# Repeated keys in two banks, masked by ScalarE and VectorE, with one of the four block transfers issued by GpSimd

## The chip, the cores and the metric

The kernel runs on one core of one Trainium2 chip. The metric is the device time of one execution in microseconds (us), here given as the median of several executions. Besides TensorE (PE), VectorE (DVE), ScalarE (ACT) and GpSimd (POOL), each with its own in-order stream of instructions, SyncE (SP) issues DMA transfers; the streams are tied together by semaphores only.

## The reference

A transformer block over 32 images of 64x64 with 3 channels. Cut to what matters:

```python
h = patches(x) @ W.T + b + pos_emb                  # 32 images x 16 tokens x 256 features
xn = layernorm(h) * ln1_w + ln1_b
q, k, v = xn @ Wq (16 heads of 16), xn @ Wk, xn @ Wv  # one head of keys and values for all
attn = softmax(q @ k.T / 4) @ v @ Wo                # over the 16 tokens of an image
for t in range(16): s = tanh(s @ A.T + xn[t] @ Wb); y[t] = s @ Wc + Dp * xn[t]
scores = h @ Wg + bg; m = top 4 of the 16 tokens by score
x2 = h + (attn + y) * m + h * skip_gate * (1 - m)
h = layernorm(h + x2 + gelu(layernorm(x2) @ W1 + b1) @ W2 + b2)
wq = ternary(weight)        # scale = mean |w| of a row; w > 0.5 scale -> +scale, < -0.5 scale -> -scale
out = layernorm(h + quantise(h @ hadamard) @ wq.T)
```

All is float32 (parts of the products are split in a high and a low half).

## The kernel before

The 512 rows (32 images x 16 tokens) are four tiles of 128 rows; features are two chunks of 128. Everything stays in the core's memories. The order of each engine's work is written out by hand in one function per engine, and each wait stands where it is in that order: what follows on the same engine waits too.

The middle part, from the first layer norm to the second, weaves three strands together.

- **The recurrence.** `scan_step(t)` on PE (L455, its products are L460, the next inputs L448), `turn(t)` on DVE (a transpose, L1031), `tanh_step(t)` on ACT (L824), for t = 1 to 15, one after another.
- **Attention.** `keys_and_values` (L480) and `queries` (L358, through the helper `product`). ACT copies the keys to `kv_cols` (L828). `repeat_keys` (L488) repeats them over the partitions with a product per tile into one bank, `bank[2]`. ACT multiplies that bank by the two columns of `mask_odd` into `k_rows` (L856, two instructions of 128x512). SP waits for both and issues four transfers `place_keys` (L299), 32 partitions and 128 KB each, which lay the keys out as a block diagonal in `blocks`. `scores(0)` and `scores(1)` (L500) need all four. The softmax is `shift_max`, `shift` (DVE, L1071, L1076), `exp_half` (ACT, L833) and `sums` (DVE, L1082). The values take the path L1126 (`v_masked`, DVE), `spread_values` (L508, PE), a copy to `v_sd` (ACT), and eight transfers of 32 KB on SP (L337), for which `attend` (L556) waits.
- **Gate and weights.** `gate_score` (DVE, L1065) and `scores_by_batch` (ACT, L862) feed the ranking on DVE (L1137 to L1145), whose mask goes back by `mask_by_row` (ACT, L868). `ternary_scales` (DVE, L1016 to L1019) releases four `ternary_part` on POOL (L1401) and a subtraction (L1447), whose result `ternary_transposes` (PE, L350) turns. `weights_hi` (ACT, L809) and POOL's `lo_part` (L1374) split the weights `w1`. `mix_states`, `mix_skip` (L582) and `mix_heads` (L591) add the recurrence's outputs and the heads in banks 2, 4 and 5.

PE's order in this stretch is: `keys_and_values`, `queries(0, 1)`, `repeat_keys`, `scan_step(4)`, `queries(1, 1)`, `spread_values`, `scan_step(5)`, `mix_states(0)`, `mix_skip(0)`, `scan_step(6)`, `mix_skip(2)`, `mix_skip(3)`, `scores(0)`, `ternary_transposes`, `scan_step(7)`, `scores(1)`, and so on. Behind the stretch come the second layer norm, the two feed-forward products, the Hadamard product and the ternary product.

Of the kernel before, what the change touches and what calls it, by code (L numbers as in the profile page):

```python
# [13 lines left out]
P = 128  # L14
B = 32
# [43 lines left out]
def vit_block(nc, x, tok_W, tok_b, tok_pos, Wg, bg, Wq, Wk, Wv, Wo, A, Wb, Wc, Dp, W1, b1, W2, b2,  # L59
              ln1_w, ln1_b, ln2_w, ln2_b, skip_gate, ffn_w, consts, row_sel, out):  # L60
    with ExitStack() as ctx:
# [100 lines left out]
        (hb2,), (gt, eq, junk) = carve(hb2_space, (NT, D)), carve(hb2_space, (T, T), (T, T), (D,))  # L162
# [72 lines left out]
        k_done, k_rows_ready, k_placed = sem("k_done"), sem("k_rows_ready"), sem("k_placed")  # L235
# [61 lines left out]
        def place_keys(queue, g):  # L297
            rows = slice(2 * g * HD, 2 * (g + 1) * HD)
            queue.dma_start(blocks[rows, 2 * g:2 * g + 2], k_rows[rows]).then_inc(k_placed, 16)  # L299

        @block.sync
        def _(sp):
# [27 lines left out]
            sp.wait_ge(k_rows_ready, 2)  # L330
            for g in range(HPC // 2):
                place_keys(sp, g)
# [15 lines left out]
        def _(pe):  # L348
# [120 lines left out]
            def queries(m, p):  # L469

                if p == 1:
                    pe.wait_ge(q_ready, m + 1)
                product(bank[6 + m][:, pair_cols(p)], [(wq_in[:, k, m * P:(m + 1) * P], None) for k in range(C)],
                        [(half_features(k, p), None) for k in range(C)]).then_inc(q_done, 1)
# [9 lines left out]
            def repeat_keys():  # L484

                pe.wait_ge(kv_ready, 1)
                for g in range(NT):
                    ins = nc.tensor.matmul(bank[2][:, tile_cols(g)], repeat[:, g], kv_cols[:], start=True, stop=True)  # L488
                ins.then_inc(k_done, 1)
                tr(bank[3][:, 0:P], kv_cols[:]).then_inc(v_done, 1)  # L490

            def scores(n):
# [3 lines left out]
                pe.wait_ge(k_placed, 16 * HPC // 2)  # L496
# [7 lines left out]

            def spread_values():
                pe.wait_ge(k_rows_ready, 2)
# [27 lines left out]
            queries(0, 1)  # L534
            pe.wait_ge(repeat_ready, 1)
            repeat_keys()
            scan_step(4)
            queries(1, 1)
            spread_values()
            scan_step(5)  # L540

# [24 lines left out]
            def mix_states(t, last=False):  # L566

                pe.wait_ge(state, TPT * (t + 1))
                pe.wait_ge(k_rows_ready, 2)
# [5 lines left out]

            def mix_skip(t):

                pe.wait_ge(skip_ready, C)
                for c in range(C):
                    tokens = xn[:, c].rearrange("q (b s) -> q s b", b=B)  # L580
                    for k in range(TPT):
                        nc.tensor.matmul(mix_dst(t)[B * k:B * k + B, c * P:(c + 1) * P], tokens[:, TPT * t + k], skip_diag[:, c],  # L582
                                         start=(t == 2 and c == 0), stop=False, skip_group_check=True)
# [924 lines left out]
```

## Time and profile before

| | us |
|---|---|
| median of 3 executions | 99.21 |
| lowest and highest | 98.37, 99.42 |
| the profiled execution | 99.36 |
| its span, first to last instruction | 97.6 |

The mean granted TensorE clock in the profiled execution is 0.986 of full speed. Between the span and the time of the same execution lie 1.76 us, before the first and behind the last instruction. All positions below are microseconds from the start of the span. PE is busy for most of it; where it waits, the column in brackets of the timeline names what released it.

### The profile page before, as it was taken

What the parts mean: (1) busy time and instruction counts of PE and PEld (TensorE: products, weight loads), DVE (VectorE), ACT (ScalarE), POOL (GpSimd) and SP (SyncE); (2) the same over time, 40 slices, a digit from 0 to 9 for tenths busy, and PEclk for the clock granted to TensorE, in tenths of its full rate; (3) what the DMA queues carried; (4) which work ended last, traced back from release to release, by engine and by line L of the source; (5) the groups of instructions that cost most, each with busy time, mean ns of one, the idle gap of its engine ahead of it and who ended that gap; (6) DMA issues with size and microseconds to landing.
All of it is one profiled execution on the core that took longest, in us unless ns stands there. A gap on an engine that the chain in (4) does not pass through costs nothing.

```text
span 97.6 us, 2980 instructions
## 1 busy us (share of the span) xinstructions
PE 84.3 (86%) x1209; PEld 72.2 (74%) x1209; DVE 65.6 (67%) x173; ACT 47.8 (49%) x115; POOL 47.0 (48%) x65
## 2 busy tenths in 40 slices
PE   4997999979999986997999999999999999886400
PEld 2376899878788565966979789989999999844200
DVE  4848985769569255795654889699548677577610
ACT  0096750041355831497769655992736932342300
POOL 7702329611603999409993497989203344000410
PEclk9999999999999999999999999999999999999995
DMA  1999977999940272100000000000000000210011
GB/s 31 388 322 337 291 164 164 270 365 368 302 149 3 59 156 64 43 24 0 7 0 7 0 3 0 7 0 0 0 0 0 7 0 5 58 48 0 0 51 56
DMA packets 9581, 9.15 MB, mean 94 GB/s; under 512 B 3552, under 2 KB 8544, under 8 KB 9568
## 3 DMA queue, kind: packets, MB, share of 16 engines
q1 hardware_dynamic: 8032, 7.52, 27.0%
q10 hardware_dynamic: 1536, 1.44, 5.0%
q8 instruction: 9, 0.15, 0.6%
q14 instruction: 4, 0.03, 0.1%
HBM read 7.65 MB, written 0.52 MB: 84 GB/s over the span
## 4 chain that ended last, share of the span: by engine, by line
PE 51%; DVE 15%; ACT 11%; ACTq 4%; issue 4%; POOL 4%; SPq 3%; DMA 3%; POOLq 1%; DVEq 0%
PE bank L358 30%; PE bank L350 8%; PE bank L448 3%; PE bank L460 3%; SPq L299 3%; DMA blocks<-k_rows 3%; ACTq L793 2%; PE bank L556 2%; POOL rstd L1379 2%; DVE early L1189 2%; ACT early_r L801 2%; DVE stats L1035 2%; ACTq L791 1%; DVE early_r L993 1%; ACT L295 1%
## 5 line engine op out<-in xcount | busy, mean ns | idle before, releaser
L358 PE MATMUL bank<-early_r 128*128 128x256 f32 x88 | 12.3, 287 | 0.6 <-DVE early_r L993 0.5
L358 PEld LDWEIGHTS bank<-early_r 128*128 128x128 f32 x88 | 11.0, 190 | 1.2 <-DVE early_r L993 0.8
L358 PE MATMUL bank<-late_r,w_hi 128*128 128x256 f32 x64 | 11.6, 286 | 0.0
L927 ACT ACTIVATE ff_space<-bank,b1c 128x256 f32<-128x256 f32 x16 | 8.0, 502 | 6.6 <-PE bank L358 6.6
L824 ACT ACTIVATE early<-turned_rows 128x64 f32<-128x64 f32 x16 | 4.1, 255 | 12.4 <-DVE turned_rows L1031 12.2
L358 PEld LDWEIGHTS bank<-late_r,w_hi 128*128 128x128 f32 x64 | 9.3, 189 | 0.1
L350 PE MATMUL bank<-cst,early 128*128 128x128 f32 x44 | 8.0, 296 | 1.5 <-DVE early L1263 1.3
L1379 POOL TENSOR_TENSOR rstd<-var,neg_half 128x2 f32<-128x2 f32 (+1 forms) x6 | 4.3, 710 | 8.5 <-DVE var L1045 5.2
L358 PE MATMUL bank<-w_hi,early_r 128*128 128x256 f32 x40 | 8.3, 286 | 0.0
L350 PEld LDWEIGHTS bank<-cst,early 128*128 128x128 f32 x44 | 5.3, 148 | 4.0 <-DVE early L1263 1.7
L1031 DVE STREAM_TRANSPOSE turned_rows<-bank 128x64 f32<-128x64 f32 x16 | 3.9, 245 | 6.2 <-PE bank L460 6.2
L993 DVE TENSOR_TENSOR early_r<-bank,early_r 128x512 fp32r<-128x512 f32 x10 | 6.6, 683 | 1.8 <-ACT early_r L801 1.7
L1374 POOL TENSOR_TENSOR w_lo<-ff_space,w_hi 128x256 fp32r<-128x256 f32 x8 | 5.8, 753 | 3.8 <-ACT w_hi L809 3.8
L460 PEld LDWEIGHTS bank<-AT,early 128*32 128x32 f32 x240 | 4.5, 109 | 3.8 <-ACT early L824 2.1
L1401 POOL TENSOR_SCALAR ternary_space<-fw_in,wsc 128x256 f32<-128x256 f32 x4 | 4.9, 1224 | 5.0 <-DVE wsc L1019 5.0
L460 PE MATMUL bank<-AT,early 128*32 128x64 f32 x240 | 6.4, 223 | 0.7 <-ACT early L824 0.6
L358 PEld LDWEIGHTS bank<-w_hi,early_r 128*128 128x128 f32 x40 | 6.4, 190 | 0.0
L358 PE MATMUL bank<-late_r,w_lo 128*128 128x256 f32 x32 | 6.4, 280 | 0.0
L448 PE MATMUL bank<-proj_in,xn_space 128*32 128x64 f32 x256 | 6.3, 229 | 0.0
L1408 POOL TENSOR_TENSOR w_lo<-ff_space,w_hi 128x256 fp32r<-128x256 f32 x8 | 6.0, 790 | 0.5 <-DVE early L1189 0.5
L1384 POOL TENSOR_TENSOR rstd<-var,neg_half 128x1 f32<-128x1 f32 x3 | 1.7, 550 | 9.6 <-DVE var L1296 8.1
L413 PE MATMUL bank<-k_rows 128*128 128x512 f32 x6 | 4.9, 948 | 1.4 <-DVE k_rows L995 1.4
(154 smaller groups left out, 222.3 us busy)
## 6 DMA issues: line engine op xcount, KB each, us to landing
ff_space<-in_L_attn_W_dram SPq DMA_DIRECT2D x2, 1024.0 KB, 8.9
early<-in_x_dram SPq DMA_DIRECT2D x3, 512.0 KB, 7.2
early<-in_L_tok_W_dram ACTq DMA_DIRECT2D x3, 256.0 KB, 3.3
x<-in_L_tok_pos_emb_dram ACTq DMA_DIRECT2D x4, 128.0 KB, 8.7
blocks<-k_rows SPq DMA_DIRECT2D x4, 128.0 KB, 2.7
out_dram<-early SPq DMA_DIRECT2D x4, 128.0 KB
cst<-in_consts_dram SPq DMA_DIRECT2D x1, 456.0 KB, 4.8
a_in<-in_L_attn_A_dram SPq DMA_DIRECT2D x1, 256.0 KB, 9.8
```

The source lines that it names most:

```text
L350: return nc.tensor.transpose(dst, src, ident if identity is None else identity)
L358: ins = nc.tensor.matmul(dst, lhs[i][a], rhs[i][b], start=first and n == 0, stop=last and n == len(passes) - 1, skip_group_check=check)
L413: nc.tensor.matmul(bank[3][:, :], warm[:, 0:P], warm, start=True, stop=True)
L448: ins = nc.tensor.matmul(scan_cols(t)[32 * g:32 * g + 32], state_in, scan_weights(wb_in, k, g), start=(t < 2 and k == 0), stop=(t == 0 and ...
L460: ins = nc.tensor.matmul(scan_cols(t)[32 * g:32 * g + 32], hid[:, k, (t - 1) * B:t * B], scan_weights(AT, k, g), start=False, stop=(k == C ...
L824: nc.scalar.activation(hid[:, :, t * B:(t + 1) * B], turned_rows[:, t % 2], ACT.Tanh).then_inc(state, 1)
L927: ins = nc.scalar.activation(dst, bank[j % 4][:, (j // 4) * D:(j // 4 + 1) * D], ACT.Gelu, bias=b1c[:, j:j + 1])
L993: return nc.vector.tensor_tensor(dst, full, hi.bitcast(F32), ALU.subtract)
L1374: nc.gpsimd.tensor_tensor(lo, full, hi.bitcast(F32), ALU.subtract).then_inc(done, 1)
L1379: nc.gpsimd.tensor_tensor(rstd[:, t:t + n], var[:, t:t + n], neg_half[:, 0:n], ALU.pow).then_inc(done, 1)
L1401: return step(nc.gpsimd.tensor_scalar(dst[:, a], fw_in[:, a], wsc[:, threshold, a:a + 1], wsc[:, 0, a:a + 1], compare, ALU.mult))
L1408: nc.gpsimd.tensor_tensor(w2_lo[:, i], w2_in[:, i], w2_hi[:, i].bitcast(F32), ALU.subtract).then_inc(w2_lo_ready, 1)
```

## The change

`repeat_keys` writes tiles 0 and 1 to `bank[2]` and tiles 2 and 3 to `bank[4]`, with a semaphore step per tile. ACT masks the first half (two instructions of 128x256) once two tiles are there, DVE the second half (two of 128x256) once four are. SP issues three of the four transfers of keys; POOL issues the fourth, behind its first `ternary_part`, for which it waits for both halves. On PE only the first chunk of `queries(0, 1)` stands ahead of `repeat_keys`, the second behind it; `mix_skip(2)` moves ahead of `scan_step(5)`, and `spread_values` behind it. On DVE `ternary_scales` moves ahead of `gate_score(2)` and `gate_score(3)`, which move behind `turn(4)`; `c_rows` moves from ahead of `turn(10)` to behind `turn(11)`. On ACT `scaled_queries(0, 1)` moves behind the masks, `scaled_queries(1, 1)` ahead of `scores_by_batch`, the copy to `v_sd` behind `tanh_step(5)`, both parts of `w1` ahead by one step or two, and `mask_by_row` behind `tanh_step(9)`, so that neither it nor a part of `w1` stands between `tanh_step(8)` and `exp_half(1)`.

The diff, without the lines that only declare semaphores and without `mix_skip`, whose text is moved unchanged to where it is needed earlier:

```diff
-        (hb2,), (gt, eq, junk) = carve(hb2_space, (NT, D)), carve(hb2_space, (T, T), (T, T), (D,))
+        (hb2,), (gt, eq), (junk,) = carve(hb2_space, (NT, D)), carve(hb2_space, (T, T), (T, T)), carve(hb2_space, (D,))
...
-        def place_keys(queue, g):
+        def repeated_keys(half):
+            return bank[(2, 4)[half]][:, 0:R // 2]
+
+        def place_keys(queue, g, done):
             rows = slice(2 * g * HD, 2 * (g + 1) * HD)
-            queue.dma_start(blocks[rows, 2 * g:2 * g + 2], k_rows[rows]).then_inc(k_placed, 16)
+            queue.dma_start(blocks[rows, 2 * g:2 * g + 2], k_rows[rows]).then_inc(done, 16)
...
-            sp.wait_ge(k_rows_ready, 2)
-            for g in range(HPC // 2):
-                place_keys(sp, g)
+            sp.wait_ge(k_rows_act, 2)
+            sp.wait_ge(k_rows_dve, 2)
+            for g in range(3):
+                place_keys(sp, g, k_placed)
...
-            def queries(m, p):
+            def queries(m, p, chunks=range(C)):
...
-                product(bank[6 + m][:, pair_cols(p)], [(wq_in[:, k, m * P:(m + 1) * P], None) for k in range(C)],
-                        [(half_features(k, p), None) for k in range(C)]).then_inc(q_done, 1)
+                for k in chunks:
+                    ins = nc.tensor.matmul(bank[6 + m][:, pair_cols(p)], wq_in[:, k, m * P:(m + 1) * P], half_features(k, p),
+                                           start=(k == 0), stop=(k == C - 1), skip_group_check=True)
+                if chunks[-1] == C - 1:
+                    ins.then_inc(q_done, 1)
...
                 for g in range(NT):
-                    ins = nc.tensor.matmul(bank[2][:, tile_cols(g)], repeat[:, g], kv_cols[:], start=True, stop=True)
-                ins.then_inc(k_done, 1)
+                    nc.tensor.matmul(repeated_keys(g // 2)[:, tile_cols(g % 2)], repeat[:, g], kv_cols[:],
+                                     start=True, stop=True).then_inc(k_done, 1)
...
-                pe.wait_ge(k_placed, 16 * HPC // 2)
+                pe.wait_ge(k_placed, 48)
+                pe.wait_ge(k_placed_pool, 16)
...
             def spread_values():
-                pe.wait_ge(k_rows_ready, 2)
                 pe.wait_ge(vm_ready, 1)
...
-            queries(0, 1)
+            queries(0, 1, range(0, 1))
             pe.wait_ge(repeat_ready, 1)
             repeat_keys()
+            queries(0, 1, range(1, C))
             scan_step(4)
             queries(1, 1)
+            mix_skip(2)
+            scan_step(5)
             spread_values()
-            scan_step(5)
...
             scan_step(6)
-            mix_skip(2)
             mix_skip(3)
...
+            act.wait_ge(mask_odd_ready, 1)
+            act.wait_ge(k_done, 2)
+            for odd in range(2):
+                nc.scalar.activation(k_rows[:, odd, 0:R // 2], repeated_keys(0), ACT.Copy,
+                                     scale=mask_odd[:, odd:odd + 1]).then_inc(k_rows_act, 1)
             scaled_queries(0, 1)
-            act.wait_ge(k_done, 1)
-            act.wait_ge(mask_odd_ready, 1)
-            for odd in range(2):
-                nc.scalar.activation(k_rows[:, odd], bank[2][:, :], ACT.Copy,
-                                     scale=mask_odd[:, odd:odd + 1]).then_inc(k_rows_ready, 1)
...
             tanh_step(4)
+            scaled_queries(1, 1)
             scores_by_batch()
-            scaled_queries(1, 1)
+            tanh_step(5)
             copy_after(vsd_done, 1, v_sd[:].rearrange("p n d -> p (n d)"), bank[3][:, :], vsd_ready)
-            tanh_step(5)
+            weights_hi(ld_w1, 32, [(w1_hi[:, 0], w1_in[:, 0])], w1_hi_ready)
             tanh_step(6)
-            weights_hi(ld_w1, 32, [(w1_hi[:, 0], w1_in[:, 0])], w1_hi_ready)
+            weights_hi(ld_w1, 32, [(w1_hi[:, 1], w1_in[:, 1])], w1_hi_ready)
             tanh_step(7)
...
             tanh_step(8)
-            mask_by_row()
-            weights_hi(ld_w1, 32, [(w1_hi[:, 1], w1_in[:, 1])], w1_hi_ready)
...
             exp_half(1)
             tanh_step(9)
+            mask_by_row()
...
-            n_gate = gate_score(2, n_gate)
-            n_gate = gate_score(3, n_gate)
-            after(n_gate)
-            nc.vector.tensor_scalar(sc_rows[:, :], sc_rows[:, :], bg_col[:, 0:1], None, ALU.add).then_inc(score_ready, 1)
-
             ternary_scales()
+            dve.wait_ge(mask_odd_ready, 1)
+            dve.wait_ge(k_done, NT)
+            for odd in range(2):
+                nc.vector.tensor_scalar(k_rows[:, odd, R // 2:], repeated_keys(1), mask_odd[:, odd:odd + 1], None,
+                                        ALU.mult).then_inc(k_rows_dve, 1)
...
             turn(4)
+            n_gate = gate_score(2, n_gate)
+            n_gate = gate_score(3, n_gate)
+            after(n_gate)
+            nc.vector.tensor_scalar(sc_rows[:, :], sc_rows[:, :], bg_col[:, 0:1], None, ALU.add).then_inc(score_ready, 1)
...
             n_sum0 = sums(0)
+            turn(10)
+            n_sum1 = sums(1)
+
+            turn(11)
             dve.wait_ge(mask_rows_ready, 1)
             after(n_gates)
             nc.vector.tensor_scalar(c_rows[:, :], m_rows[:, :], gate[:, 0:1], gate[:, 1:2],
                                     ALU.mult, ALU.add).then_inc(mask_ready, 1)
-            turn(10)
-            n_sum1 = sums(1)
-
-            turn(11)
...
             pool.wait_ge(wsc_ready, 1)
-            for a in range(C):
+            ternary_part(wpos, 0, 1, ALU.is_gt)
+            pool.wait_ge(zeros_dve, 2)
+            pool.wait_ge(zeros_pool, 2)
+            pool.wait_ge(k_rows_act, 2)
+            pool.wait_ge(k_rows_dve, 2)
+            place_keys(pool, 3, k_placed_pool)
+            ternary_part(wneg, 0, 2, ALU.is_lt)
+            for a in range(1, C):
                 ternary_part(wpos, a, 1, ALU.is_gt)
                 n_tern = ternary_part(wneg, a, 2, ALU.is_lt)
```

`mix_states` waits for `k_rows_act` and `k_rows_dve` where it waited for `k_rows_ready`.

## Rows read from the trace of the kernel before

**Rows 1.** The page: busy time, share of the span and instructions of each engine.

```profile
PE 84.3 (86%) x1209; PEld 72.2 (74%) x1209; DVE 65.6 (67%) x173; ACT 47.8 (49%) x115; POOL 47.0 (48%) x65
```

**Rows 2.** The chain that ended last, in order of time: start us, us, what.

```profile
30.64 1.27 ACT k_rows L856 x2
...
32.00 0.64 SPq L299
...
32.68 1.52 SPq L299
...
34.24 0.59 SPq L299
...
34.87 2.47 DMA blocks<-k_rows
```

**Rows 3.** Timeline of PE: start us, us, line, tiles, count [idle before, releaser].

```profile
28.58 1.13 PE L358 MATMUL bank<-xn_space,proj_in 128*128 128x256 f32 x4
29.54 1.05 PE L488 MATMUL bank<-kv_cols,repeat 128*128 128x128 f32 x8
...
30.64 0.43 PE L460 MATMUL bank<-AT,early 128*32 128x64 f32 x16
...
31.96 1.11 PE L508 MATMUL bank<-hb_space,cst 128*128 128x512 f32 x2
...
35.14 1.06 PE L582 MATMUL bank<-early,xn_space 128*32 128x128 f32 x32
37.48 1.08 PE L500 MATMUL bank<-blocks,early 128*32 128x128 f32 x32 [1.27 <-DMA blocks<-k_rows]
...
39.08 0.43 PE L460 MATMUL bank<-AT,early 128*32 128x64 f32 x16
...
44.44 0.43 PE L460 MATMUL bank<-AT,early 128*32 128x64 f32 x16 [0.60 <-ACT early L824]
```

**Rows 4.** Timeline of DVE, columns as in rows 3.

```profile
28.43 0.41 DVE L1065 SCALAR_TENSOR_TENSOR hb_space<-h,wg_row 128x256 f32<-128x256 f32 x1
...
29.56 0.68 DVE L1016 TENSOR_REDUCE wsc<-fw_in 128x2 f32<-128x512 f32 x1
...
30.81 0.69 DVE L1126 TENSOR_TENSOR hb_space<-bank,cst 128x512 f32<-128x512 f32 x1
...
35.57 0.37 DVE L1141 TENSOR_TENSOR hb_space<-hb_space,cst 32x256 f32<-32x256 f32 x1
35.98 1.38 DVE L1142 TENSOR_TENSOR hb_space<-hb_space 32x256 f32<-32x256 f32 x1
```

**Rows 5.** Groups of DVE instructions by line and form: line, tiles, count | busy us, mean ns.

```profile
L1195 DVE TENSOR_SCALAR xn_space<-bank,ln2w,ln2b 128x256 f32<-128x256 f32 x2 | 1.1, 533 | 0.0
```

**Rows 6.** Timeline of POOL, columns as in rows 3.

```profile
30.82 4.85 POOL L1401 TENSOR_SCALAR ternary_space<-fw_in,wsc 128x256 f32<-128x256 f32 x4 [4.96 <-DVE wsc L1019]
35.76 1.32 POOL L1447 TENSOR_TENSOR fw_in<-ternary_space 128x512 f32<-128x512 f32 x1
```

**Rows 7.** Timeline of ACT, columns as in rows 3.

```profile
28.70 0.27 ACT L828 COPY kv_cols<-bank 128x128 f32<-128x128 f32 x1
...
33.79 0.26 ACT L824 ACTIVATE early<-turned_rows 128x64 f32<-128x64 f32 x1
...
41.84 0.80 ACT L868 COPY m_rows<-m_bt 32x4 f32<-32x4 f32 x4
42.66 1.05 ACT L809 CAST w_hi<-ff_space 128x1024 fp32r<-128x1024 f32 x1
43.62 0.62 ACT L833 ACTIVATE early<-early 128x512 f32<-128x512 f32 x1
```

**Rows 8.** DMA issues by line: count, KB of each, median us from issue to landing.

```profile
proj_in<-in_L_attn_Wb_dram SPq DMA_DIRECT2D x1, 256.0 KB, 10.4
...
late_r<-v_sd SPq DMA_DIRECT2D x8, 32.0 KB, 2.3
```

**Rows 9.** Timeline of the DMA queue of SP: start us, us, line, tiles, count.

```profile
35.51 5.74 SPq L337 DMA_DIRECT2D late_r<-v_sd  x8
```

More of the change, by code:

```diff
@@ L234, in vit_block @@
         repeat_ready = sem("repeat_ready")
-        k_done, k_rows_ready, k_placed = sem("k_done"), sem("k_rows_ready"), sem("k_placed")
+        k_done, k_rows_act, k_rows_dve, k_placed = sem("k_done"), sem("k_rows_act"), sem("k_rows_dve"), sem("k_placed")
+        k_placed_pool = sem("k_placed_pool")
         vsd_done, vsd_ready, v_placed = sem("vsd_done"), sem("vsd_ready"), sem("v_placed")
@@ L503, in scores, with mix_skip @@
                 ins.then_inc(s_done, 1)
+            def mix_skip(t):
+                pe.wait_ge(skip_ready, C)
+                for c in range(C):
+                    tokens = xn[:, c].rearrange("q (b s) -> q s b", b=B)
+                    for k in range(TPT):
+                        nc.tensor.matmul(mix_dst(t)[B * k:B * k + B, c * P:(c + 1) * P], tokens[:, TPT * t + k], skip_diag[:, c],
+                                         start=(t == 2 and c == 0), stop=False, skip_group_check=True)
             def spread_values():
-                pe.wait_ge(k_rows_ready, 2)
                 pe.wait_ge(vm_ready, 1)
@@ L568, in mix_states @@
                 pe.wait_ge(state, TPT * (t + 1))
-                pe.wait_ge(k_rows_ready, 2)
+                pe.wait_ge(k_rows_act, 2)
+                pe.wait_ge(k_rows_dve, 2)
                 pe.wait_ge(ld_wc, 16)
@@ L574, in mix_states @@
                     ins.then_inc(y_done, 1)
[L576 to L583, printed above, removed]
             def mix_heads(t, last=True):
```

## The prediction

> **What bounds the kernel now.** I read the page first. PE is busy for 86% of the span [rows 1] and of the other engines none for more than 67%, so a gain has to come out of PE's idle time or out of its work. The change removes no work of PE: it splits `queries(0, 1)` in two and moves `mix_skip(2)` and `spread_values`. So I looked for PE's waits next, in its timeline. Between 28 and 51 us PE is idle twice for long: 1.27 us before `scores(0)` at 37.48, released by the transfers of keys, and 0.60 us before `scan_step(10)` at 44.44, released by ACT [rows 3]. Everything else in that stretch follows without a gap worth naming. These two add up to 1.87 us, and that is about the most the change can win here, because PE would then be the bound all the way.
>
> The chain that ended last tells how the first wait comes about. The two masks on ACT take 30.64 to 31.91; then SP issues four transfers one behind another, starting at 32.00, 32.68, 34.24 and 34.87, and the fourth lands 2.47 us after its issue begins, at 37.34 [rows 2]. The second issue alone took 1.52 us where the others took about 0.6. The second wait lies on ACT: behind `tanh_step(8)` stand `mask_by_row` (0.80 us), then half of `w1` (1.05 us), and only then `exp_half(1)` at 43.62, behind which `tanh_step(9)` waits, and so `scan_step(10)` [rows 7].
>
> **The change, part by part.**
>
> *Keys, up to the masks.* With one chunk of `queries(0, 1)` ahead of it instead of two, `repeat_keys` starts half of 29.54 - 28.58 = 0.96 us earlier, at 29.06 [rows 3]. Its input, the keys copied by ACT, is there by then: the copy runs from 28.70 to 28.97 [rows 7]. The eight matmuls end 1.05 us later at 30.11, the first four of them at about 29.66 [rows 3]. ACT starts at 29.7 with two instructions of half the old size; 1.27 us for both of before [rows 2] becomes some 0.85 at most, so ACT is done by 30.55. DVE starts when all four tiles are there, at 30.15. The trace has no mask on DVE; its nearest row is a tensor_scalar of 128x256 out of a PSUM bank, 0.53 us [rows 5], and the two overlap a little, so 0.8 to 1.07 us; I take 0.95 and have both halves at 31.1 instead of 31.9. DVE must be free for that: `ternary_scales` took from 29.56 to 30.71, and moved into the place of the gate scores at 28.43 it ends at about 29.6 [rows 4]. It is done half a microsecond before DVE is wanted.
>
> *Transfers.* SP now issues three. If the slow second issue comes again, the third starts 34.24 - 32.00 = 2.24 us behind the first, which starts at 31.2, and lands 2.47 later: 31.2 + 2.24 + 2.47 = 35.9. If it doesn't, about 35.0. That is 1.4 us or more ahead of 37.34, of which 0.8 comes from the masks and 0.63 from the issue that is gone [rows 2].
>
> *The transfer from GpSimd.* No DMA is issued by POOL in this trace. Its landing is bounded from below by the 2.47 us from issue that the same transfer took on SP [rows 2], and from above by the slowest landing of an SP load, 10.4 us while the queues were full [rows 8]. I take 3 to 4 us, near the row of the same transfer, since the DMA engines have little else to do at that time. From 31.1 it lands at about 35. What it costs POOL's own stream lies between 0.59, an SP issue, and 1.52, the slow one [rows 2]; I take 1.0. The Trainium skill speaks against this part: SBUF — State Buffer, in "SBUF: two separate sides", says that a DMA issued from the GpSimd queue has its descriptors generated on GpSimd's own cores and starves while a VectorE instruction holds the port that both share; DMA: Bandwidth & Descriptors, "SWDGE vs HWDGE vs iDMA", says that transfers issued by SP and ACT never touch that path. What the trace shows of the two engines in each other's way is one instruction: DVE's addition at 35.98 took 1.38 us beside 0.37 for its neighbour of the same size, and it ended just after POOL's subtraction, 35.76 to 37.08 [rows 4, 6]. That is the other direction, so the rule stays open here.
>
> *What PE does meanwhile.* Its work from 28.58 to the end of `mix_skip(3)` is the same, in another order, and it was unbroken before, ending at 35.14 + 1.06 = 36.20 [rows 3]. I went through its new waits. `scan_step(4)` stays at 30.64. `mix_skip(2)` fills 31.96 to 32.5. `scan_step(5)` at 32.5 wants `tanh_step(4)`, which waits for `turn(4)` on DVE behind the masks and `v_masked` (0.69 us [rows 4]), so 31.1 + 0.6 + 0.25 + 0.25 = 32.2: just in time. `spread_values` at 32.85 finds `v_masked` ready since 31.75. `scan_step(6)` at about 35.5 wants `tanh_step(5)`, which ACT now starts behind `scores_by_batch`: the gate scores take 29.56 - 28.43 = 1.13 us [rows 4] behind `turn(4)`, so until 33.0, the four copies 0.8 more, and the tanh starts at 33.8, as it did before at 33.79 [rows 7]. So PE still reaches `scores(0)` at 36.2, the keys are there at 35.9, and the scores start at 36.2 to 36.3 instead of 37.48. **First gain: 1.2 us.** The cover is thin: 0.3 us. A landing later than 36.1 costs one for one.
>
> *Ternary weights.* `ternary_transposes` on PE stands behind `scores(0)` and would want its input at about 37.3. POOL starts 1.1 us earlier, at 29.65; one part of 4.85 / 4 = 1.21 us ends at 30.9, the transfer is issued from 31.1 to 32.1, three more parts take 3.64 and the subtraction 1.32 [rows 6]: 37.1. An issue of 1.0 us costs nothing, one of 1.52 costs 0.3 us, and what is behind POOL's wait, three parts and the subtraction, follows it.
>
> *Softmax and recurrence behind the scores.* `scan_step(7)` moves from 39.08 to 37.8 [rows 3]. DVE finishes the ranking at about 38.0 (its addition meets POOL's subtraction as before), so `turn(7)` runs at 38.3. From there the old intervals give `exp_half(0)` at 39.9 and the second shift done at 41.35. With neither the mask nor `w1` in the way, `exp_half(1)` starts then and not at 43.62, and `tanh_step(9)` at about 42.0. PE gets to `scan_step(10)` at 44.44 - 0.60 - 1.25 = 42.6. So the wait of 0.60 us goes. **Second gain: 0.6 us.** What was in the way has cover where it now stands: `mask_by_row` runs 42.2 to 43.0, and the copy of the first transposed probabilities behind it delays `tanh_step(10)` to 43.7, when PE needs it at 43.8. That is the next thing to be late, by nothing or by 0.2 us. Half of `w1` on ACT at 34.5 and the other at 36.3 fall into idle time of ACT; POOL gets them sooner. `c_rows` ready at 44.6 is in time for the gated rows at 45.2.
>
> *Values.* The copy to `v_sd` moves from 33.1 to about 34.0, because `spread_values` is later and `tanh_step(5)` ahead of it. SP's eight issues took 5.74 us from 35.51 [rows 9], behind the keys; now they start at 34.6, end at 40.4 and the last, issued 0.6 before that, lands 2.3 us later [rows 8] at about 42, when `attend(0)` wants it at 44.3. Nothing.
>
> *Behind the stretch.* From `scan_step(13)` on, the chain goes back and forth between PE, DVE, ACT and POOL with no fixed time in it, so a gain carried past 51 us arrives at the end. `base` and `w2` parts on POOL start as much earlier as their inputs.
>
> **The sum.** 1.2 + 0.6 = 1.8, less 0.15 for `tanh_step(10)` and small waits that move in: 1.65 us. The span of 97.6 becomes 95.95; with the 1.76 us outside it, 97.7, beside 99.36 for the profiled execution. The median shown is 0.15 below that one, so 99.21 - 1.65 = 97.56, which I give as 97.6.
>
> **The rivals.**
>
> *The ternary weights or the recurrence take the place of one wait.* If POOL is held at the transfer, `ternary_transposes` waits. DVE's instructions up to the end of the gate scores run until 33.0; a POOL held until then gives the subtraction's end at 33.0 + 3.64 + 1.32 = 38.0, 0.7 us after PE wants it. 97.6 + 0.7 = 98.3. This is also where the shared-port rule of the skill, named above, would put the time. For it: margins of 0.2 us throughout, POOL saturated from 30.8 to 40. Against it: most of DVE's work there reads PSUM. A second wait of that size (the mask's copies before `tanh_step(10)`) gives the same figure.
>
> *The fourth transfer is hidden, but nothing is gained.* Setting up transfers from a third engine could cost at the ends of the program, outside the span. There is no row for it; the lower bound is nothing, the upper one I take as the 1.76 us that lie there now, once more: 97.6 + 1.76 = 99.4. Against it: SP and ACT issue within the first microsecond of the span without visible preparation.
>
> *Slower: the transfer from GpSimd lands late.* Until 36.1 it costs nothing (5 us from issue). Beyond it, one for one, and it undoes both gains at 38.0, 6.9 us from issue. The slow rows show that 8 to 10 us occur [rows 8]. At 8.7 us the scores start at 39.9, 2.4 us later than before, less the 0.6 of the second gain: 99.2 + 1.8 = 101.0. Against it: those rows come from a time of full queues, and at 31 us these are nearly empty.
>
> *The first gain alone.* If exp_half(1) turns out not to hold the recurrence, 0.6 stays: 98.2, taken together with the first rival.
>
> **How the numbers follow.** The forecast has 0.53, at 97.6 with its own range 96.9 to 98.1. One wait replaced has 0.22 at 98.2 to 98.3, the cost at the ends 0.11 at 99.4, the late transfer 0.14 at 101.0. A measurement of this kernel can tell about 1%, so faster is below 98.2 and slower above 100.2. Faster takes the forecast and 0.08 of the first rival, 0.61; same takes the rest of it and the ends, 0.25; slower 0.14. The range of 8 in 10 takes in the forecast, the first rival and part of the third case: 96.9 to 99.2.
>
> **What the profile after would show.** The masks end near 31.1 and SP's first issue follows at once; three key transfers on SP's queue; PE's row of L500 starts at 36.2 with no idle time or little; `exp_half(1)` starts near 41.4; `scan_step(10)` near 42.6 with no wait on ACT. Wrong would be: a wait of PE before the scores that is released by the transfer from POOL, a wait before `ternary_transposes` released by POOL, a DVE mask of clearly over 0.55 us each, or a span that falls by 1.7 us while the time doesn't.

## The result and the profile after

The changed kernel was timed beside the kernel before in three comparisons:

| comparison | before, median us | changed, median us | ratio | 95% interval |
|---|---|---|---|---|
| the result | 99.66 | 99.31 | 0.9928 | 0.9900 to 0.9956 |
| second | 100.02 | 99.05 | 0.9897 | 0.9859 to 0.9935 |
| third | 99.41 | 98.65 | 0.9966 | 0.9934 to 0.9998 |

The medians are of all executions, while the ratio leaves out those over 1.5% slower than the fastest of their kernel, so it isn't the quotient of the medians. By the ratios the changed kernel is faster, by 0.3 to 1.0 us, 0.7 us on the mean of the three, and none of the intervals reaches 1. I forecast 1.65 us, and 97.6 us with a range of 96.9 to 99.2. On the 99.21 us that the forecast starts from, the ratio 0.9928 makes 98.5 us: in the range, but less than half of the gain, and above the 98.2 us below which the prediction speaks of faster.

Positions in one execution can't be held against those in another as they stand: in these traces the stretch begins anywhere from 27.2 to 30.2 us, for the most part because the loads ahead of it land at different times (DVE's wait for its first part of `in_x_dram` is 0.16 us in the first trace of the kernel before and 2.88 us in the longest case). So from here on a position with a plus is counted from K, the start of the products of `keys_and_values` (L480 before, L488 in the changed kernel). For the trace of [rows 3] K is 28.00, one row ahead of the first shown there:

```profile
28.00 0.64 PE L480 MATMUL bank<-xn_space,wkv_in 128*32 128x128 f32 x16
```

The last column, the end of the span after K, leaves the jitter ahead of it out.

| trace | K | scores(0) | ternary_transposes | scan_step(10) | mix_heads | end |
|---|---|---|---|---|---|---|
| before, the one ahead of the prediction | 28.00 | +9.48 | +10.49 | +16.44 | +23.34 | +69.60 |
| before, second | 27.81 | +9.25 | +10.26 | +16.21 | +23.13 | +69.69 |
| before, third | 29.61 | +8.45 | +9.46 | +15.42 | +22.34 | +68.59 |
| changed, first | 27.27 | +9.13 | +10.24 | +15.95 | +22.91 | +69.33 |
| changed, second | 29.36 | +8.04 | +10.02 | +15.30 | +22.20 | +68.64 |
| changed, third | 28.53 | +8.04 | +10.03 | +15.29 | +22.20 | +68.47 |

The page of the third trace, beside [rows 1]:

```profile
PE 84.7 (87%) x1209; PEld 72.3 (75%) x1209; DVE 66.5 (69%) x175; ACT 47.7 (49%) x115; POOL 47.6 (49%) x66
```

PE is no less the bound than before, and its work is the same. The wait before the scores is gone in all three traces of the changed kernel, and the wait for ACT before `scan_step(10)` too. In two of the three a new one has come. The third trace's timeline of PE (columns as in rows 3):

```profile
28.53 0.64 PE L488 MATMUL bank<-xn_space,wkv_in 128*32 128x128 f32 x16
...
36.57 1.07 PE L509 MATMUL bank<-blocks,early 128*32 128x128 f32 x32
38.56 0.66 PE L355 MATMUL bank<-cst,fw_in 128*128 128x128 f32 x4 [0.92 <-POOL fw_in L1468]
...
43.82 0.43 PE L465 MATMUL bank<-AT,early 128*32 128x64 f32 x16
```

The first of these rows is K. `scores(0)` follows the work ahead of it with no bracket where [rows 3] had 1.27 us, and the matmuls after it, `ternary_transposes`, wait 0.92 us for POOL's subtraction (L1468, the same as L1447 before). `scan_step(10)` at 43.82 has no bracket either.

The chain that ended last tells where the subtraction's lateness comes from (the same trace; start us, us, what):

```profile
31.28 0.49 DVE k_rows L1132
31.77 0.02 issue
31.79 0.04 POOLq L1461
31.84 0.58 issue
32.41 0.74 POOL blocks L303
33.15 0.07 issue
33.22 3.85 POOL ternary_space L1415 x3
37.06 0.07 issue
37.14 1.38 POOL fw_in L1468
38.51 0.04 issue
38.56 0.66 PE bank L355 x4
```

It no longer runs through SP and the landing of the keys [rows 2] but through POOL (POOLq is POOL's sequencer; "issue" is time in which an engine waits for nothing that the profile shows): the last mask ends at 31.77, POOL's wait is released, then nothing that the profile can name for 0.58 us, then 0.74 us of transfer issue, then the remaining three parts and the subtraction.

POOL's own timeline in the same trace, beside [rows 6]:

```profile
30.22 1.23 POOL L1415 TENSOR_SCALAR ternary_space<-fw_in,wsc 128x256 f32<-128x256 f32 x1 [3.83 <-DVE wsc L1029]
32.41 0.74 POOL L303 DMA_DIRECT2D blocks<-k_rows  x1 [0.97 <-DVE k_rows L1132]
33.22 3.84 POOL L1415 TENSOR_SCALAR ternary_space<-fw_in,wsc 128x256 f32<-128x256 f32 x3
37.14 1.37 POOL L1468 TENSOR_TENSOR fw_in<-ternary_space 128x512 f32<-128x512 f32 x1
```

The first part ends at 31.45 and the next starts at 33.22: from the one to the other POOL does nothing but wait for and issue the transfer, 1.77 us. The landings of the keys, from the DMA issues of this trace (count, KB, median us):

```profile
blocks<-k_rows SPq DMA_DIRECT2D x3, 128.0 KB, 2.8
blocks<-k_rows POOLq DMA_DIRECT2D x1, 128.0 KB, 2.9
```

POOL's lands at 32.41 + 2.9 = 35.3, when PE wants it at 36.57. SP's third issue starts at 33.51 and lands 2.8 us later, at 36.3: 0.3 us before PE wants it.

The first trace of the changed kernel went another way. PE lost 0.79 us inside `scan_step(4)`, with nothing in the profile that it waited for, and then the ranking on DVE met POOL's subtraction and came late:

```profile
31.08 0.41 PE L465 MATMUL bank<-AT,early 128*32 128x64 f32 x11 [0.79 <-issue]
```

```profile
36.38 1.35 DVE L1155 TENSOR_TENSOR hb_space<-hb_space,cst 32x256 f32<-32x256 f32 x1
37.76 0.83 DVE L1156 TENSOR_TENSOR hb_space<-hb_space 32x256 f32<-32x256 f32 x1
38.63 0.41 DVE L1158 TENSOR_REDUCE rank<-hb_space 32x16 f32<-32x256 f32 x1
39.08 0.16 DVE L1159 TENSOR_SCALAR m_bt<-rank 32x16 f32<-32x16 f32 x1
39.16 0.25 DVE L1041 STREAM_TRANSPOSE turned_rows<-bank 128x64 f32<-128x64 f32 x1
```

`scan_step(7)` had ended at 38.53, and `turn(7)` (the last row) starts only at 39.16. From this trace alone two stories could be told, the ranking and the gap, and neither of them is GpSimd's transfer. The experiments began with them.

### The profile page after: what moved, and what is told of

Same layout as the page of the kernel before. It is cut to its first block, busy times and chain, and to the rows that moved or that the text cites. A ratio compares the mean times of both kernels' runs of the same rounds, so it can differ in the third digit from the quotient of the medians.

```text
span 96.6 us, 2989 instructions
## 1 busy us (share of the span) xinstructions
PE 84.7 (88%) x1209; PEld 72.2 (75%) x1209; DVE 66.5 (69%) x175; ACT 47.9 (50%) x115; POOL 48.6 (50%) x66
## 3 DMA queue, kind: packets, MB, share of 16 engines
q10 hardware_dynamic: 1536, 1.44, 5.4%
## 4 chain that ended last, share of the span: by engine, by line
PE 61%; DVE 15%; ACT 7%; issue 4%; ACTq 4%; POOL 3%; POOLq 1%; DVEq 0%
PE bank L363 31%; PE bank L355 9%; PE bank L465 4%; PE bank L479 4%; PE bank L453 3%; ACTq L803 2%; PE bank L575 2%; PE bank L520 2%; DVE early L1203 2%; ACT early_r L811 2%; ACTq L801 2%; DVE early_r L1003 1%; DVE hb_space L1155 1%; ACT L296 1%; PE bank L602 1%
## 5 line engine op out<-in xcount | busy, mean ns | idle before, releaser
L1415 POOL TENSOR_SCALAR ternary_space<-fw_in,wsc 128x256 f32<-128x256 f32 x4 | 5.4, 1344 | 3.9 <-DVE wsc L1029 3.8
```

Of the source, the lines that this page charges most:

```text
L1415: return step(nc.gpsimd.tensor_scalar(dst[:, a], fw_in[:, a], wsc[:, threshold, a:a + 1], wsc[:, 0, a:a + 1], compare, ALU.mult))
```

## The experiments

**Which wait is the changed kernel's own?** First the changed kernel again, unchanged.

> The changed kernel once more, for a second trace. Theory A: what holds the recurrence is the ranking on VectorE (L1155 to L1159), which meets GpSimd's subtraction and w1 splits; it shows again as a first addition or product of well over 1 us and a turn(7) that starts 0.5 us or more after scan_step(7) has ended. Theory B: the loss is the gap of 0.79 us inside scan_step(4) on PE, released by nothing that the profile shows; if it belongs to the kernel it stands at the same matmul again, if it belongs to the one execution it is gone. Ratio 0.99 to 0.996 by both.

Ratio 0.9897 (0.9859 to 0.9935). Both stories fall with this trace: the gap in `scan_step(4)` is gone, and the ranking is done 1.1 us before `turn(7)` is wanted.

```profile
38.67 0.68 DVE L1159 TENSOR_SCALAR m_bt<-rank 32x16 f32<-32x16 f32 x1
40.47 0.25 DVE L1041 STREAM_TRANSPOSE turned_rows<-bank 128x64 f32<-128x64 f32 x1 [1.11 <-PE bank L465]
```

DVE waits for PE, and PE waits for POOL, 0.93 us before `ternary_transposes`.

**The ranking.** The two operations that break ties between equal scores are left out; the rest is the changed kernel.

```diff
             turn(6)
             after(n)
-            after(step(nc.vector.tensor_tensor(eq[:], eq[:], earlier[0:B].rearrange("b (t s) -> b t s", s=T), ALU.mult)))
-            n = step(nc.vector.tensor_tensor(gt[:], gt[:], eq[:], ALU.add))
-            after(n)
             after(step(nc.vector.tensor_reduce(rank[:, :], gt[:], AX.X, ALU.add)))
```

> The changed kernel without the product with earlier and the addition (the two operations that break ties between equal scores are left out). They take 0.4 us each when nothing holds them and 1.35 and 0.83 us in the trace. Theory A (the ranking holds turn(7) and with it the softmax): turn(7) starts as soon as scan_step(7) ends, 0.6 to 0.8 us sooner, and the time falls by 0.5 to 0.8 us against the changed kernel, a ratio near 0.985 to the kernel before. Theory B (the gap on PE alone is the loss): no change beyond 0.1 us.

Ratio 0.9873 (0.9820 to 0.9926), within the interval of the changed kernel beside it. In its trace PE waits 0.76 us for POOL again and `mix_heads` starts at +22.13 (changed: +22.20). The ranking costs nothing as long as POOL holds PE up.

**GpSimd's transfer taken away.**

```diff
-            for g in range(3):
+            for g in range(4):
                 place_keys(sp, g, k_placed)
...
-                pe.wait_ge(k_placed, 48)
-                pe.wait_ge(k_placed_pool, 16)
+                pe.wait_ge(k_placed, 64)
...
             ternary_part(wpos, 0, 1, ALU.is_gt)
-            pool.wait_ge(zeros_dve, 2)
-            pool.wait_ge(zeros_pool, 2)
-            pool.wait_ge(k_rows_act, 2)
-            pool.wait_ge(k_rows_dve, 2)
-            place_keys(pool, 3, k_placed_pool)
             ternary_part(wneg, 0, 2, ALU.is_lt)
```

> The changed kernel with all four transfers of keys on SP and none on GpSimd. Theory A (PE reaches the scores 1 us or more after the keys have landed): no effect beyond 0.2%, the fourth transfer lands about 0.6 us later, still ahead of scores(0), GpSimd starts its subtraction 0.8 us sooner and the ranking on VectorE meets it all the same. Rival (the prediction's margin of 0.3 us): the fourth landing ends PE's wait again and the time rises by 0.3 to 0.9 us.

> All four transfers of keys on SP again, to narrow the interval. Theory (GpSimd's transfer delays the ternary weights, for which PE waits 0.9 us): ratio to the kernel before 0.980 to 0.988, PE without a wait from the keys' products to the heads. Rival (the better figure of the first time was chance): ratio 0.988 to 0.994, as the changed kernel has it.

> All four transfers on SP, a third time, on the same chip as the changed kernel. Theory: 0.004 to 0.009 below the changed kernel's ratio, scan_step(10) 14.3 to 15.0 us after the keys' products begin, no wait for GpSimd. Rival: the two kernels agree within 0.2%.

Ratios 0.9835 (0.9773 to 0.9896), 0.9881 (0.9796 to 0.9966) and 0.9835 (0.9787 to 0.9883). Each is below that of the changed kernel on its chip where there was one: 0.9897 (0.9859 to 0.9935) beside the first, where the intervals overlap, and 0.9966 (0.9934 to 0.9998) beside the last, where they don't meet. The last pair was expected 0.004 to 0.009 apart, with 0.989 to 0.995 for the changed kernel; it is 0.0131 apart, so the size of the gain is less certain than its sign. What I had expected of the first by theory A, no effect beyond 0.2%, was wrong: I had looked at the keys' landing and not at the ternary weights. The traces:

| all four on SP | scores(0) | ternary_transposes | scan_step(10) | mix_heads | end |
|---|---|---|---|---|---|
| first | +8.05 | +9.03 | +14.32 | +21.22 | +67.63 |
| second | +8.73 | +9.74 | +15.02 | +21.94 | +68.52 |
| third | +8.22 | +9.23 | +14.52 | +21.42 | +67.72 |

In none of the three does PE wait for POOL. In the second it waits 0.17 us for the keys before the scores, behind a second issue of 1.51 us on SP, and has lost 0.34 us inside `scan_step(4)` before that. POOL in the first of them:

```profile
31.85 4.92 POOL L1414 TENSOR_SCALAR ternary_space<-fw_in,wsc 128x256 f32<-128x256 f32 x4 [3.82 <-DVE wsc L1028]
36.85 1.54 POOL L1462 TENSOR_TENSOR fw_in<-ternary_space 128x512 f32<-128x512 f32 x1
```

The subtraction ends at 38.39, which is +8.22, 0.8 us before PE asks for it. The Trainium skill has the rule for this, in DMA: Bandwidth & Descriptors, "Issuing engines are not separate DMA queues": transfers from several engines end up on the same DMA engines, and spreading them saves only the time that a sequencer spends on issuing. These runs agree as far as they go: the fourth transfer saved SP one issue, 0.63 us, and that was behind PE's own work. What the issue cost POOL was not behind it.

**Twice the dose.** Two transfers on POOL, two on SP.

```diff
-            for g in range(3):
+            for g in range(2):
                 place_keys(sp, g, k_placed)
...
+            place_keys(pool, 2, k_placed_pool)
             place_keys(pool, 3, k_placed_pool)
```

> The changed kernel with two transfers on GpSimd and two on SP. Theory (each transfer issued by GpSimd holds up the ternary weights): the second adds 0.75 to 0.85 us, ternary_transposes waits 1.6 to 1.8 us for GpSimd's subtraction instead of 0.93, the ratio rises by 0.007 to 0.009 to about 0.998. Rival (the wait for the key rows is what costs GpSimd, not the issue): less than 0.3 us more.

Ratio 1.0020 (0.9949 to 1.0092), where about 0.998 was expected. The wait before `ternary_transposes` is 1.67 us, as the theory had it:

```profile
38.91 0.66 PE L355 MATMUL bank<-cst,fw_in 128*128 128x128 f32 x4 [1.67 <-POOL fw_in L1469]
```

The second transfer adds 0.51 us of issue to POOL, and the three parts behind take 4.33 us instead of 3.84. The issue is shorter than the 0.75 to 0.85 us expected of it; the slower parts, which I did not expect, make up for it.

**The second gain by itself, three ways.** ScalarE's order put back in the changed kernel, put back in the one with all four on SP, and changed alone in the kernel before. The edit, here in the direction of the first two:

```diff
             tanh_step(6)
-            weights_hi(ld_w1, 32, [(w1_hi[:, 1], w1_in[:, 1])], w1_hi_ready)
...
             tanh_step(8)
+            mask_by_row()
+            weights_hi(ld_w1, 32, [(w1_hi[:, 1], w1_in[:, 1])], w1_hi_ready)
...
             exp_half(1)
             tanh_step(9)
-            mask_by_row()
```

In the kernel before, `c_rows` goes behind `turn(11)` with it.

> The changed kernel with mask_by_row and the second half of w1 put back between tanh_step(8) and exp_half(1) on ScalarE. Theory: this is where most of what was gained came from; exp_half(1) starts 1.1 us later than in the changed kernel, scan_step(10) waits for ScalarE, and the time rises by 0.9 to 1.2 us, to a ratio of 1.00 to 1.005. Rival (the reorder on ScalarE is hidden by the ranking): less than 0.3 us.

> All four transfers on SP, and mask_by_row and the second half of w1 back between tanh_step(8) and exp_half(1). This leaves the first gain (the wait before the scores) alone. Theory: ScalarE ends its 1.85 us of work there later than VectorE's second shift, PE waits 1.0 to 1.3 us before scan_step(10), the ratio is 0.010 to 0.013 above that of the run with all four on SP and ScalarE's order changed. Rival: PE's wait before scan_step(10) stays 0.6 us as in the kernel before, and the ratio rises by 0.006.

> The kernel before with nothing but ScalarE's reorder around exp_half(1): mask_by_row behind tanh_step(9), the second half of w1 ahead of tanh_step(7), c_rows behind turn(11) on VectorE. Theory (the second gain as predicted): the wait of 0.60 us before scan_step(10) goes, ratio 0.992 to 0.996. Rival (the softmax's own chain holds that step anyway): no wait goes and the ratio is 0.998 to 1.002.

Ratios 0.9953 (0.9915 to 0.9991), 0.9925 (0.9880 to 0.9969) and 0.9946 (0.9900 to 0.9992). The wait before `scan_step(10)` comes back at 0.60 and 0.61 us in the first two:

```profile
45.34 0.43 PE L465 MATMUL bank<-AT,early 128*32 128x64 f32 x16 [0.60 <-ACT early L834]
```

and is gone in the third. `scan_step(10)` moves by +15.98 - 15.30 = 0.68 us in the first. I had expected 0.9 to 1.3 us in the first two, because `exp_half(1)` moves by 1.0 us (+15.15 against +14.15); 0.3 us of that is PE's own slack. The 0.6 us of the prediction were right in all three traces. The times agree, but say less: 0.0056 and 0.0044 of the ratio lost against the kernels with the new order (0.9897 and 0.9881), with intervals that overlap, and 0.0054 gained against the kernel before, with an interval just clear of 1.

**The first gain: is the wait of 1.27 us always there?** `b_act` told something else too. Up to the scores it is the kernel before, and yet PE waited there 0.28 us:

```profile
38.23 1.08 PE L500 MATMUL bank<-blocks,early 128*32 128x128 f32 x32 [0.28 <-DMA blocks<-k_rows]
```

So the kernel before was traced twice more.

> The kernel before once more, for a second trace. Theory: the wait of 1.27 us before scores(0) that the prediction counts on belongs to executions in which SP's second issue of keys takes 1.5 us, and that happens when a 16 KB code transfer (queue q8) runs at the same moment; where the issue takes 0.6 us, PE waits 0.25 to 0.35 us. Rival: the wait is 1.2 us or more in every execution of the kernel before, and 0.28 us in the kernel with ScalarE's reorder came from that reorder.

> The kernel before a third time, for a third trace. Theory and rival as for the second: wait before scores(0) of 0.25 to 0.35 us with a second issue of 0.6 us, of 1.2 to 1.3 us with one of 1.5 us, and the long issue only beside a code transfer.

The waits before the scores are 1.03 and 0.23 us, so the small one doesn't come from ScalarE's reorder. In the two traces, PE's timeline, one row of each:

```profile
37.06 1.08 PE L500 MATMUL bank<-blocks,early 128*32 128x128 f32 x32 [1.03 <-DMA blocks<-k_rows]
```

```profile
38.06 1.08 PE L500 MATMUL bank<-blocks,early 128*32 128x128 f32 x32 [0.23 <-DMA blocks<-k_rows]
```

What differs is one issue of keys on SP, here the second. In the second trace (the first two issues, then the third with the fourth behind it):

```profile
31.81 0.63 SPq L299 DMA_DIRECT2D blocks<-k_rows  x1
32.49 1.37 SPq L299 DMA_DIRECT2D blocks<-k_rows  x1
33.90 0.59 SPq L299 DMA_DIRECT2D blocks<-k_rows  x1
34.53 0.59 SPq L299 DMA_DIRECT2D blocks<-k_rows  x1
```

In the third all four take 0.6 us, from 33.61. The long issue goes with a 16 KB transfer of code (queue q8) at about the same moment. Over the 16 traces of this study, with the time at which the code transfer runs:

| trace | first issue starts | longest issue behind it, us | code transfer at |
|---|---|---|---|
| before, first and second | 32.00, 31.81 | 1.52, 1.37 | 32.7, 32.5 |
| without the tie break; all on SP, second | 31.71, 31.79 | 1.53, 1.51 | 32.3, 32.6 |
| two on GpSimd; all on SP with ScalarE's order back | 31.31, 31.54 | 1.12, 1.05 | 31.5, 31.5 |
| changed, third; all on SP, third | 31.85, 31.60 | 0.95, 0.97 | 32.1, 31.9 |
| the two last experiments below | 31.83, 30.52 | 0.96, 0.93 | 32.1, 31.3 |
| before, third; before with ScalarE's reorder | 33.61, 33.74 | 0.6 | 32.1, 32.3 |
| changed, second; all on SP, first; ScalarE's order back | 32.67, 33.48, 32.67 | 0.6 | 31.8, 32.7, 31.8 |
| changed, first | 30.59 | 0.6 | 32.5 |

It is the second issue that is long in nine of the ten, and the third (at 31.82) in the last experiment. All ten have the code transfer during the first two issues or within 0.1 us of them, at the start of the long issue or up to 0.7 us before it; the six others have it 0.78 us or more before the first issue, or behind the last. It is a coincidence seen 16 times out of 16, not a cause that an experiment has switched on and off.

**Why does a transfer hold GpSimd for 1.77 us?** 0.32 us of it is the wait for the last mask, 0.73 the issue, 0.07 the way to the next part. The other 0.65 us lie between the mask's end and the start of the issue, in every trace of the changed kernel, and in every one `v_masked` runs on DVE in that time and ends 0.05 us before the issue starts. That could be a port that DVE holds.

```diff
+            turn(4)
             dve.wait_ge(ld_cst, 16)
             dve.wait_ge(v_done, 1)
...
                                     ALU.mult).then_inc(vm_ready, 1)
-            turn(4)
```

> The changed kernel with v_masked behind turn(4) on VectorE instead of right behind the masks. In every trace of the changed kernel GpSimd's transfer begins 0.65 us after the last mask has ended, and v_masked, which runs in that time, ends 0.04 us before it. Theory P (a port that VectorE holds keeps GpSimd from starting): with turn(4) there instead, the transfer begins 0.1 to 0.2 us after the last mask, the ternary weights are ready 0.45 us sooner, the ratio falls by 0.004. Theory L (a fixed latency between the semaphore and a transfer of GpSimd): it begins 0.65 us after the last mask again, and nothing changes beyond 0.1 us.

DVE and POOL in its trace:

```profile
30.86 0.88 DVE L1132 TENSOR_SCALAR k_rows<-bank,mask_odd 128x256 f32<-128x256 f32 x2 [0.78 <-PE bank L496]
31.73 0.25 DVE L1041 STREAM_TRANSPOSE turned_rows<-bank 128x64 f32<-128x64 f32 x1
31.90 0.65 DVE L1137 TENSOR_TENSOR hb_space<-bank,cst 128x512 f32<-128x512 f32 x1
```

```profile
32.39 0.73 POOL L303 DMA_DIRECT2D blocks<-k_rows  x1 [0.97 <-DVE k_rows L1132]
```

The mask ends at 31.74, the issue starts at 32.39: 0.65 us again, and it starts in the middle of `v_masked`, which ends at 32.55. Ratio 0.9917 (0.9852 to 0.9982), PE's wait 0.93 us as before. Theory P falls; the latency does not hang on `v_masked`. DVE was not idle in that time either, but none of its instructions ends where the issue starts.

The other test puts the transfer one part later, where nothing is left to wait for:

```diff
             ternary_part(wpos, 0, 1, ALU.is_gt)
+            ternary_part(wneg, 0, 2, ALU.is_lt)
             pool.wait_ge(zeros_dve, 2)
...
             place_keys(pool, 3, k_placed_pool)
-            ternary_part(wneg, 0, 2, ALU.is_lt)
```

> The changed kernel with GpSimd's transfer behind its second ternary_part instead of its first. The rows are ready by then, so GpSimd has nothing to wait for. Theory (the stay of 1.77 us at the transfer is 0.32 us of waiting for the rows, 0.65 us of latency or port, 0.73 us of issue): the stay falls to 0.8 us if the 0.65 us hang on a wait or on VectorE, to 1.45 us if they are paid by any transfer; the wait before ternary_transposes falls from 0.92 to 0 or to 0.6 us. The fourth part of the keys lands about 8.0 us after the keys' products begin, when PE wants it at 8.05, so up to 0.3 us may come back there. Ratio 0.003 to 0.008 below the changed kernel's.

```profile
28.88 2.44 POOL L1415 TENSOR_SCALAR ternary_space<-fw_in,wsc 128x256 f32<-128x256 f32 x2 [3.82 <-DVE wsc L1029]
31.27 0.75 POOL L303 DMA_DIRECT2D blocks<-k_rows  x1
32.07 2.47 POOL L1415 TENSOR_SCALAR ternary_space<-fw_in,wsc 128x256 f32<-128x256 f32 x2
34.63 1.30 POOL L1468 TENSOR_TENSOR fw_in<-ternary_space 128x512 f32<-128x512 f32 x1
```

Where its semaphores are there already, the transfer follows the part ahead of it with no gap, and the stay is 0.80 us instead of 1.77. The last mask ended at 30.43 here, 0.84 us before the issue starts, so this trace doesn't tell whether the 0.65 us are not spent at all or pass behind the second part; a transfer behind an event less than 0.65 us old was not tried. The subtraction ends at 35.93, +8.73, and PE does not wait for it: `ternary_transposes` at +9.38, `mix_heads` at +21.55, the end at +67.90. Ratio 0.9790 (0.9674 to 0.9905). This version and the one with all four on SP are clearly faster than the kernel before. Beside it on the chip stood not the changed kernel itself but the one with `v_masked` moved, at 0.9917, and its interval overlaps with this one's, which rests on four executions; for the one with all four on SP the third comparison is clear. Which of the two is the better one is not told.

## Why the prediction was wrong

**The steps that held.** The masks: both halves were to be ready at 31.1, which is +3.1; in the third trace DVE's end at 31.77 - 28.53 = +3.2, and its two masks took 0.88 us together, with 0.95 taken. PE's new waits: in the second and third trace none of those I went through came, and PE reached the scores at +8.04 where 36.2 - 28.0 = +8.2 was forecast. The transfers: SP's last landed at +7.8 in the third trace, with 35.9 - 28.0 = +7.9 forecast, 0.3 us ahead of PE, as thin as the prediction had it; in the second it was 0.5 us ahead. GpSimd's was 1.3 and 1.0 us ahead. The second gain, 0.6 us: right in the three traces that tested it. The values: no wait. DVE's ranking, which was to end at 38.0, was in time except in the first trace, behind the gap on PE.

**The step that failed first: the ternary weights, "An issue of 1.0 us costs nothing".** I had POOL's stay as 1.0 us from the last mask, and the subtraction's end at 31.1 + 1.0 + 3.64 + 1.32 = 37.06, which is +9.06. It came at 38.51 - 28.53 = +9.98. The difference of 0.92 us has these terms: from the last mask to the next part 1.45 us instead of 1.0, because the 0.65 us between the mask's end and the issue had no term in the sum; the mask itself 0.14 later; the three parts 3.84 instead of 3.64; the subtraction 1.37 instead of 1.32; a gap between them of 0.08. On the other side PE asked for it at +9.09 and +9.11 in the second and third trace and not at 37.3 - 28.0 = +9.3, so the forecast's margin of 0.2 us was gone as well. What was to be nothing was a wait of 0.92 us. Taken away, it gave 0.0062 and 0.0131 of the ratio back in the two comparisons on one chip; doubled, it put the wait at 1.67. The mechanism stood there as the first rival, with 0.7 us and 0.22; that I gave it a fifth of the chance although my own margin was 0.2 us and the latency of the issue had no row was the error of judgement. The sum with this term, 1.65 - 0.92, is 0.73 us, close to the 0.7 us measured; but that agreement is partly luck, as the next point shows.

**The second: the first gain of 1.2 us was read from one execution.** [rows 2] has an issue of 1.52 us, and I asked of the changed kernel only whether it would come again. It does not come every time in the kernel before either: its wait before the scores was 1.27, 1.03 and 0.23 us in three traces, and 0.28 in the fourth with the same instructions up to there. Against the third trace the changed kernel gains 8.45 - 8.04 = 0.41 us at the scores, gains 0.59 at `scan_step(10)` and loses 0.92 at the ternary weights: +15.42 to +15.29. Against the first trace the same balance is 1.44 + 0.60 - 0.93 = 1.1, and `scan_step(10)` moved from +16.44 to +15.29. The mean over the traces is 16.02 before and 15.51 after, 0.5 us, beside 0.7 us in the times. So part of what the change does is to make the scores independent of how SP's issues fall, and its gain differs with that. With three transfers or four on SP the keys come before PE in every trace but one (0.17 us). So it is the earlier masks, ready at +3.2 where they were at 31.91 - 28.00 = +3.9, and not the fourth transfer, that did it. What of this is the two banks and the two engines, and what the chunk of `queries` moved behind, was not taken apart.

**The rivals.** The first was right in kind and in size at its one place (0.7 us forecast, 0.92 measured). The cost at the ends of the program did not show: the third trace has 98.81 us of time and 97.0 of span, 1.8 us outside it, as in the kernel before. (One execution of the changed kernel, the first trace, had 3.6 us outside its span; the 19 beside it had 1.75 to 1.92.) The transfer from GpSimd was not late: it landed 3.9, 3.2 and 2.9 us from issue in the three traces of the changed kernel, against 3 to 4 taken. The shared port of the Trainium skill (SBUF — State Buffer, "SBUF: two separate sides") was not what held GpSimd here: with `v_masked` moved, the 0.65 us stayed. `v_masked` reads one input from a PSUM bank, and no run put a DVE instruction with both inputs in SBUF into the 0.65 us, so more than this one instruction is not excluded. One of that kind began with the issue in the third trace (L1075, 32.44, 0.38 us), and neither it nor the issue took longer than otherwise. Between compute instructions of the two engines something of the kind did show, in the first trace, where DVE's product took 1.35 us beside POOL's subtraction.

Open: what the 0.65 us between the semaphore and GpSimd's issue are; and why PE lost 0.79 us inside `scan_step(4)` in the first trace. Smaller gaps at the same place, 0.34 us each, are in the second trace with all four on SP and in the last experiment (the row of its 16 matmuls takes 0.77 us instead of 0.43); two of the three changed traces have none.

## What to carry to other kernels

Before a gain is put on a wait, look at whether the wait is there in another execution: a stall that rests on one long DMA issue may be a coincidence, and here it was 1.27 us in one trace and 0.23 in another. When an engine gets a transfer to issue in the middle of a stream of its own work, cost it as the wait plus the latency behind the wait plus the issue, and ask who waits for what stands behind it; put it where its semaphores have been reached already (0.84 us before, in the one case tried here). A margin of 0.2 us against a cost that has no row is no margin.

## What the runs showed of the hardware

- A transfer issued by GpSimd held it for 0.73 to 0.75 us, a second one right behind it 0.50 us. If GpSimd had to wait for a semaphore first, 0.65 us more passed between the event and the start of the issue, in seven traces of seven; in the one trace with the event 0.84 us before, no gap showed.
- One issue of SP, 0.59 to 0.64 us otherwise, took 0.93 to 1.53 us in the ten traces in which a 16 KB code transfer ran at its start or up to 0.7 us before; in the other six none did. That the one causes the other was not tested.
- DVE instructions with two inputs in SBUF took 1.35 to 1.39 us when they began within 0.3 us behind the start of GpSimd's subtraction (1.3 us long), where 0.37 to 0.41 us is what the same ones take otherwise; one that began just before it took 0.41 us. Beside its `ternary_part` instructions of this kind took 0.37 to 0.67 us.
- The start of one and the same stretch varied by 3.0 us over the 16 traces (K from 27.2 to 30.2), which is more than any effect studied here.
